# A graph-attention and mixture-of-experts kernel on one core: the last eight tokens per partition split into two parts with gates of their own

## The chip, the cores and the metric

The kernel runs on 1 core of one Trainium2 chip. The metric is the device time of one execution in microseconds (us); less is better.

## What is computed

A 4 x 128 x 32 x 32 image goes through a normalization over channels and a similarity-weighted convolution that is added to it. Its 4096 positions are then tokens of 128 features: layer norm, a graph attention layer over 524288 edges that yields four scores per token, the two best of four experts with softmax weights, and the weighted sum of the experts' outputs added to the token.

```python
x = x + conv(ln_c(x), W, b)              # sim = relu(xn.T @ xn)**2, applied to W @ x + b
t = to_tokens(x); tn = ln_t(t)
h = (tn @ W_gat).reshape(M, HEADS, NUM_EXPERTS)
e = leaky_relu((h * att_src).sum(-1)[src] + (h * att_dst).sum(-1)[dst], 0.2)
ee = exp(e - segment_max(e, dst)[dst])
alpha = ee / (segment_sum(ee, dst)[dst] + 1e-16)
agg = segment_sum(h[src] * alpha[:, :, None], dst).reshape(M, HEADS * NUM_EXPERTS) + b_gat
scores = layernorm(agg, ln_gamma, ln_beta).reshape(M, HEADS, NUM_EXPERTS).mean(1)
topk_s, topk_i = top_k(scores, 2); w = softmax(topk_s)
out = sum over ei of where(topk_i == ei, w, 0).sum(-1)[..., None] * (gelu(tn @ W1[ei] + b1[ei]) @ W2[ei] + b2[ei])
x = from_tokens(t + out)
```

## The kernel before

Token n sits in partition n % 128 at place t = n // 128, so a partition holds T = 32 tokens. They are cut in two ways. Eight chunks j of four tokens (QT = 4) are the unit of the experts, the scaling by gates, the transposes and the stores. Four groups g of eight tokens (GT = 8) are the unit of the edges: GpSimd gathers the features of the edges' sources with 32 indirect DMAs for a group, 128 in all (L601). Of the last group the first 20 gathers serve its upper half (tokens 28 to 31) and the last 12 complete its lower half (tokens 24 to 27), so the upper half's logits can be made earlier. HALF is 4.

Every engine has its order written out by hand and waits on semaphores. ScalarE rearranges gathered features (`relayout`, `relayout_last(u)`, u = 1 the upper half), VectorE makes the logits from them (`logits`, `logits_last`), ScalarE their exponentials (`weights`, `weights_last`), and VectorE sums (`sums`, `sums_last`). All of a group's sums done, the scores of its tokens can be made.

Scores, ranks and gates run per part. `PARTS_OF` has three parts: tokens 0 to 15, 16 to 23 and 24 to 31. For a part, `shares` (VectorE) feeds `finish_exp` (ScalarE), then come `scores` and `ranks` (VectorE), `finish_gate` (ScalarE) and `gates` (VectorE), which raises `s_gate`. The first parts take the inverse square root in `scores` by Newton steps on VectorE; the last part takes it from ScalarE's Sqrt (`last_std`) while VectorE goes on.

With the gates of a part, each of its chunks is scaled: the four experts' outputs in `Y` times four gates, into one of five buffers `acc`. Chunks 0 and 1 (`EARLY_V`) are scaled by VectorE, 2 to 5 (`EARLY`) by ScalarE, a quarter q at a time between its other work, and 6 and 7 (`LATE`) at the end by ScalarE, VectorE (`mix`, which also adds two or three of the four) and GpSimd together. TensorE transposes each chunk by a matmul with the identity, which adds up the experts in PSUM (L848): for four parts 16 matmuls a chunk, each of which stands as two records (passes) in the trace. Ahead of chunk 6 it runs 12 matmuls that nobody reads (L829). VectorE adds the result to `x_sb` (`store`), and SyncE sends it out; the last chunk goes out in two halves.

A branch (`dve.If(full)`) holds a path for inputs that overflow the fixed lists; it isn't taken here.

The order on VectorE from the second part on is the one that the change touches most:

```python
shares(1); scale_early(1); scores(1); ranks(1)
logits_last(1); gates(1); sums_last(1)
store(0); store(1); store(2)
logits_last(0); shares(2); sums_last(0)
scores(2); ranks(2); gates(2)
mix(6); mix(7); store(3) ... store(7)
```

Of the kernel before, what the change touches and what calls it, by code (L numbers as in the profile page):

```python
# [13 lines left out]
P = 128  # L14
BATCH, C, HW = 4, 128, 1024
N = BATCH * HW
T = N // P
# [90 lines left out]
def build(nc, x, conv_w, conv_b, w_gat, att_src, att_dst, b_gat, ln_gamma, ln_beta, w1, b1, w2, b2, edges, out):  # L108
    ctx = ExitStack()
    with ctx:  # L110
# [3 lines left out]
        def sem(name):  # L114
            return ctx.enter_context(nc.semaphore(name))
# [228 lines left out]
        s_mixa = sem("scaled_by_act")  # L344
        s_mixp = sem("scaled_by_pool")
        s_mixv = sem("mixed_by_dve")
# [58 lines left out]
        def gates_of(j):  # L405

            return [t1 > QT * j for _, t1 in PARTS_OF].index(True) + 1

        def scaled_by(act_takes, j):

            if j == LATE[0]:
                return (0, 1) if act_takes else ()
            return (0,) if act_takes else (1,)

        @block.sync
        def _(sp):
# [81 lines left out]
            out_v = out.rearrange("b c h w -> c b (h w)")  # L498
            for j in range(J + 1):
                sp.wait_ge(s_o, j + 1)  # L500
                at, width = (j * CH, CH) if j < J - 1 else ((J - 1) * CH + (j - J + 1) * CH // 2, CH // 2)
                b, n = divmod(at, HW)
                sp.dma_start(out_v[:, b, n:n + width], x_sb[:, at:at + width]).then_inc(s_st, 16)
# [3 lines left out]
        def _(pool):  # L507
# [99 lines left out]
            with pool.If(full):  # L607
# [9 lines left out]
                for k in range(PARTS):  # L617
                    with pool.Fori(0, PT) as i:
# [5 lines left out]
                        nc.gpsimd.sem_inc(s_dfree, 1)  # L624


            for j in LATE[1:]:
                pool.wait_ge(s_gate, gates_of(j))
                pool.wait_ge(s_Y, QT * (j + 1))
                if j >= ACCS:  # L630
                    pool.wait_ge(s_tr, j - ACCS + 1)
                for q in range(QT):
                    t = QT * j + q
                    for e in scaled_by(False, j):
                        last = nc.gpsimd.tensor_scalar(acc[j % ACCS][:, e, q, :], Y[:, t, e * C:(e + 1) * C], gate[:, t, e:e + 1], 0.0, ALU.mult, ALU.add)
                last.then_inc(s_mixp, 1)

        @block.tensor
        def _(pe):
# [181 lines left out]

            for j in range(J):
                parts = {LATE[0]: (0, 1, 2), LATE[1]: (1, 2)}.get(j, range(EXPERTS))
                if j in LATE:
                    if j == LATE[0]:
# [5 lines left out]
                if j in EARLY_V:  # L831
                    pe.wait_ge(s_mixve, j + 1)
                elif j in EARLY:
                    pe.wait_ge(s_mixe, j - EARLY[0] + 1)
                elif j == LATE[1]:
                    pe.wait_ge(s_mixp, 1)
                if j == 2:
                    pe.wait_ge(s_Y, T)
                for q in range(QT):
                    if j == LATE[0]:  # L840
                        pe.wait_ge(s_mixa, q + 1)
                    to = MIX_BANKS[j]
                    if j == J - 1 and q >= QT // 2:

                        pe.wait_ge(s_o, 1)
                        to = MIX_BANKS[0]
                    for i in parts:
                        last = mm(bank[to][:, q * P:(q + 1) * P], acc[j % ACCS][:, i, q, :], ident[:, :], start=(i == parts[0]), stop=(i == parts[-1]))  # L848
                    if j == J - 1 and q == QT // 2 - 1:
                        last.then_inc(s_tr, 1)  # L850
                last.then_inc(s_tr, 1)

        @block.scalar
        def _(act):
# [177 lines left out]
            def last_std():  # L1032
                ts = slice(*PARTS_OF[2])
                act.wait_ge(s_lastvar, 1)
                A(st[0][:, ts], st[1][:, ts], ACT.Sqrt, bias=eps_t[:, :], scale=1.0 / HE).then_inc(s_laststd, 1)

            def scale(j):

                act.wait_ge(s_gate, gates_of(j))
                act.wait_ge(s_Y, QT * (j + 1))  # L1040
                if j >= ACCS:
                    act.wait_ge(s_tr, j - ACCS + 1)
                for q in range(QT):
                    t = QT * j + q
                    for e in scaled_by(True, j):
                        last = A(acc[j % ACCS][:, e, q, :], Y[:, t, e * C:(e + 1) * C], ACT.Copy, scale=gate[:, t, e:e + 1])
                    last.then_inc(s_mixa, 1)
# [76 lines left out]
        def _(dve):  # L1124
# [510 lines left out]
            def store(j):  # L1635
                dve.wait_ge(s_tr, j + 1)
                n = slice(j * CH, (j + 1) * CH)
                if j < J - 1:
                    V.tensor_tensor(x_sb[:, n], x_sb[:, n], bank[MIX_BANKS[j]][:, :], ALU.add).then_inc(s_o, 1)
                    return  # L1640

                for i in range(2):
                    dve.wait_ge(s_tr, j + 1 + i)
                    n = slice(j * CH + i * CH // 2, j * CH + (i + 1) * CH // 2)
                    V.tensor_tensor(x_sb[:, n], x_sb[:, n], bank[MIX_BANKS[0 if i else j]][:, i * CH // 2:(i + 1) * CH // 2], ALU.add).then_inc(s_o, 1)
# [30 lines left out]
            def scores(i):  # L1676
# [20 lines left out]
                chain(V.tensor_tensor(v_agg2, v_agg, v_agg, ALU.mult))  # L1697
                if i == 2:

# [123 lines left out]
            def mix(j):  # L1823

                dve.wait_ge(s_tr, j - ACCS + 1)
                ts = slice(QT * j, QT * (j + 1))
                for e in range(EXPERTS // 2, EXPERTS):
                    step(V.tensor_tensor(acc[j % ACCS][:, e], Y[:, ts, e * C:(e + 1) * C],
                                         gate[:, ts, e:e + 1].to_broadcast([P, QT, C]), ALU.mult))
                dve.wait_ge(s_d, done[0])  # L1830
                both = V.tensor_tensor(acc[j % ACCS][:, 2], acc[j % ACCS][:, 2], acc[j % ACCS][:, 3], ALU.add)  # L1831
                if j == LATE[0]:
                    both.then_inc(s_mixv, 1)
                else:

                    chain(both)
                    dve.wait_ge(s_mixa, 2 * QT)
                    V.tensor_tensor(acc[j % ACCS][:, 2], acc[j % ACCS][:, 2], acc[j % ACCS][:, 0], ALU.add).then_inc(s_mixv, 1)

# [32 lines left out]
            with dve.If(full):  # L1872
                dense_maxima(2)
            shares(2)
            sums_last(0)
            dve.wait_ge(s_d, done[0])
            with dve.If(full):
                dense_sums(2)
# [29 lines left out]
```

## Time and profile before

| | |
|---|---|
| median of 3 runs | 381.12 us (381.11 to 382.78) |
| profiled execution, its own time | 384.83 us |
| its span (first to last instruction) | 383.1 us |
| busy: TensorE, VectorE | 346.6 us (90%), 318.9 us (83%) |
| busy: ScalarE, GpSimd | 229.2 us (60%), 199.6 us (52%) |
| mean granted TensorE clock | 0.982 |

The rows further down are of this one profiled execution. Times are us from the start of the span unless marked ns. In an instruction row, "[1.02 <-PE bank L848]" says that the engine stood idle for 1.02 us before it, until the thing named. PE is TensorE, PEld its weight loads, DVE VectorE, ACT ScalarE, POOL GpSimd, SP SyncE. A granted clock of 1.00 is 2.4 GHz, 0.50 is 1.2 GHz.

### The profile page before, as it was taken

What the parts mean: (1) busy time and instruction counts of PE and PEld (TensorE: products, weight loads), DVE (VectorE), ACT (ScalarE), POOL (GpSimd) and SP (SyncE); (2) the same over time, 40 slices, a digit from 0 to 9 for tenths busy, and PEclk for the clock granted to TensorE, in tenths of its full rate; (3) what the DMA queues carried; (4) which work ended last, traced back from release to release, by engine and by line L of the source; (5) the groups of instructions that cost most, each with busy time, mean ns of one, the idle gap of its engine ahead of it and who ended that gap; (6) DMA issues with size and microseconds to landing.
All of it is one profiled execution on the core that took longest, in us unless ns stands there. A gap on an engine that the chain in (4) does not pass through costs nothing.

```text
span 383.1 us, 6686 instructions
## 1 busy us (share of the span) xinstructions
PE 346.6 (90%) x2066; PEld 233.5 (61%) x2066; DVE 318.9 (83%) x1355; ACT 229.2 (60%) x454; POOL 199.6 (52%) x207
## 2 busy tenths in 40 slices
PE   5889989999999999988999979999799949989945
PEld 3835455656565645445858656976676526579835
DVE  0399999999997899997993997999684959787795
ACT  3377858786868686734260545334636646999640
POOL 3132245464534230212877777787777777776021
PEclk9999999999999999999999999999899997999998
DMA  6950000000038000012011100110012211122003
GB/s 217 419 150 3 0 1 2 1 3 0 0 51 126 3 1 0 2 17 22 8 8 10 10 7 9 9 8 8 9 10 11 8 9 7 9 11 64 29 1 137
DMA packets 14667, 13.38 MB, mean 35 GB/s; under 512 B 8732, under 2 KB 12836, under 8 KB 14247
## 3 DMA queue, kind: packets, MB, share of 16 engines
q1 hardware_dynamic: 10534, 11.64, 10.9%
q0 software_dynamic: 4096, 1.32, 6.1%
q8 instruction: 15, 0.25, 0.3%
q14 instruction: 22, 0.17, 0.2%
HBM read 10.42 MB, written 2.52 MB: 34 GB/s over the span
## 4 chain that ended last, share of the span: by engine, by line
DVE 40%; POOL 35%; issue 12%; PE 6%; DMA 5%; ACT 1%; POOLq 0%; DVEq 0%; SPq 0%
POOL G L601 35%; DVE work L1209 7%; DVE work L1205 6%; DVE work L1147 6%; DVE work L1143 6%; DVE half_k L1143 2%; DVE work L1265 2%; PE bank L848 2%; DMA work<-cold_d 2%; DVE work L1398 1%; PE bank L651 1%; PE bank L666 1%; DVE work L1257 1%; PE bank L659 1%; DMA x_sb<-in_x 1%
## 5 line engine op out<-in xcount | busy, mean ns | idle before, releaser
L601 POOL DMA_INDIRECT G<-feat_d,slot_s x128 | 135.3, 1057 | 46.3 <-issue 38.7
L972 ACT ACTIVATE hid<-bank,b_sb 128x512 f32<-128x512 f32 x64 | 42.6, 691 | 63.1 <-PE bank L708 63.0
L708 PE MATMUL bank<-xc,w_sb 128*128 128x512 f32 (+1 forms) x128 | 62.8, 618 | 10.9 <-ACT hid L972 10.9
L720 PEld LDWEIGHTS bank<-w_sb,hid 128*128 128x128 f32 x512 | 62.2, 196 | 14.2 <-issue 9.6
L764 PE MATMUL bank<-work 128*128 128x512 f32 x128 | 66.4, 601 | 3.2 <-POOL work L542 1.6
L720 PE MATMUL bank<-w_sb,hid 128*128 128x128 f32 x512 | 64.3, 282 | 3.2 <-ACT hid L972 3.2
L936 ACT ACTIVATE work<-bank 128x512 f32<-128x512 f32 x64 | 38.3, 600 | 19.0 <-PE bank L756 18.2
L708 PEld LDWEIGHTS bank<-xc,w_sb 128*128 128x128 f32 x128 | 21.8, 194 | 33.7 <-ACT hid L972 22.0
L941 ACT ACTIVATE work<-work 128x512 f32<-128x512 f32 x64 | 40.1, 628 | 0.0
L1366 DVE TENSOR_SCALAR work<-both_b 128x264 bf16<-128x264 bf16 x192 | 33.3, 348 | 6.9 <-PE bank L730 6.1
L1372 DVE TENSOR_SCALAR work<-both_b 128x264 bf16<-128x264 bf16 x192 | 33.2, 347 | 0.8
L764 PEld LDWEIGHTS bank<-work 128*128 128x128 f32 x128 | 22.0, 189 | 18.4 <-issue 11.2
L548 POOL TENSOR_TENSOR hid<-xc,G 128x512 f32<-128x512 f32 x6 | 7.7, 1284 | 45.5 <-ACT G L901 45.5
L848 PE MATMUL bank<-ident,work 128*128 128x128 f32 x232 | 28.1, 285 | 3.6 <-DVE work L1831 2.8
L848 PEld LDWEIGHTS bank<-ident,work 128*128 128x128 f32 x232 | 27.7, 201 | 4.0 <-DVE work L1831 3.0
L1205 DVE MAX8 work<-work 128x8 f32<-128x128 f32 x128 | 29.6, 281 | 0.0
L1209 DVE MATCH_REPLACE8 work<-work 128x128 f32<-128x128 f32 x96 | 25.8, 277 | 0.0
L756 PE MATMUL bank<-work 128*128 128x512 f16 x64 | 24.2, 379 | 0.0
L754 PE MATMUL bank<-work 128*128 128x512 f16 x64 | 24.2, 379 | 0.0
L755 PE MATMUL bank<-work 128*128 128x512 f16 x64 | 24.2, 379 | 0.0
L730 PE MATMUL bank<-work 128*128 128x128 bf16 x396 | 23.9, 221 | 0.3 <-DVE work L1372 0.3
L1143 DVE MAX8 work<-work 128x8 f32<-128x192 f32 (+3 forms) x76 | 23.6, 350 | 0.6
(241 smaller groups left out, 581.0 us busy)
## 6 DMA issues: line engine op xcount, KB each, us to landing
work<-in_L_ffn_edge_index SPq DMA_DIRECT2D x2, 2048.0 KB, 12.9
x_sb<-in_x SPq DMA_DIRECT2D x4, 512.0 KB, 13.7
G<-feat_d,slot_s POOLq DMA_INDIRECT x128, 2.9
out<-x_sb SPq DMA_DIRECT2D x7, 256.0 KB, 2.2
work<-cold_d SPq DMA_DIRECT2D x8, 192.0 KB, 4.9
w_sb<-in_L_ffn_W SPq DMA_DIRECT2D x1, 512.0 KB
w_sb<-in_L_ffn_W SPq DMA_DIRECT2D x2, 256.0 KB
feat_d<-F SPq DMA_DIRECT2D x1, 280.0 KB, 7.0
```

The source lines that it names most:

```text
L601: pool.indirect_dma_start(out=G[:, g * S + i, :], out_offset=None, in_=feat_d[:, :], in_offset=bass.IndirectOffsetOnAxis(ap=slot_s[:, g, i ...
L708: mm(bank[f][:, :], w1_sb[:, e, f * P:(f + 1) * P], xc[:, bass.ds(j * CH, CH)], start=True, stop=True).then_inc(s_hid, 1)
L720: last = mm(bank[2 + q][:, (e - 1) * C:e * C], hid[:, (e - 1) % 2, f, q * P:(q + 1) * P], w2_sb[:, e - 1, f, :], start=False, stop=(e == E ...
L764: mm(bank[B_OUT + k2 % 2][:, :], tT[:, b * MT + m2, :], sim2[:, (i - LAG) % 4, :], start=(m2 == 0), stop=(m2 == MT - 1)).then_inc(s_out, 1)
L848: last = mm(bank[to][:, q * P:(q + 1) * P], acc[j % ACCS][:, i, q, :], ident[:, :], start=(i == parts[0]), stop=(i == parts[-1]))
L936: A(relu_b[:, i % 2, :], bank[i % 2][:, :], ACT.Relu, scale=1.0 / UNIT ** 2).then_inc(s_relu, 1)
L941: A(sim2[:, (i - 1) % 4, :], relu_b[:, (i - 1) % 2, :], ACT.Square).then_inc(s_R, 1)
L972: A(hid[:, e % 2, f, :], bank[f][:, :], ACT.Gelu, bias=b1_sb[:, e, f:f + 1]).then_inc(s_gelu, 1)
L1143: at[n] = step(V.max(outs[n][:, TAKE * r:TAKE * (r + 1)], values[n]))
L1205: at[n] = step(V.max(outs[n], chunks[n]))
L1209: at[n] = step(V.match_replace(chunks[n], outs[n], chunks[n], -2 * EMPTY))
L1366: pause(j, V.tensor_scalar(plane(oh_lo, j), values(lo_b, r), float(j), None, ALU.is_equal))
```

## The change

The last part is split: tokens 28 to 31 (the last group's upper half, chunk 7) become a third part, tokens 24 to 27 (chunk 6) a fourth. The third part's shares, scores, ranks and gates are put on VectorE between `sums_last(1)` and `logits_last(0)`, with the first three stores spread among them. Chunk 7 is scaled by ScalarE like the other early ones, and transposed and stored before chunk 6. Chunk 6 alone is late; ScalarE scales two of its experts and VectorE mixes the other two. VectorE scales chunk 2 in ScalarE's place, and chunks 0 and 1 earlier than before. GpSimd scales nothing any more, and the 12 matmuls ahead of the late chunk are gone. Scaling on ScalarE moves up by one chunk: chunk 3 is where 2 was, 4 where 3 was. How the one-hot planes are made is as it was.

```diff
-PARTS_OF = [(0, 2 * GT), (2 * GT, 3 * GT), (3 * GT, T)]
-EARLY_V = range(2)
-EARLY = range(2, 6)
-LATE = range(3 * GT // (CH // P), J)
+PARTS_OF = [(0, 2 * GT), (2 * GT, 3 * GT), (3 * GT + HALF, T), (3 * GT, 3 * GT + HALF)]
+EARLY_V = range(3)
+EARLY = (3, 4, 5, 7)
+LATE = (6,)
+MIXED = (*EARLY_V, *EARLY, *LATE)
...
         def _(pool):
...
-            for j in LATE[1:]:
-                pool.wait_ge(s_gate, gates_of(j))
-                pool.wait_ge(s_Y, QT * (j + 1))
...
-                        last = nc.gpsimd.tensor_scalar(acc[j % ACCS][:, e, q, :], Y[:, t, e * C:(e + 1) * C], gate[:, t, e:e + 1], 0.0, ALU.mult, ALU.add)
-                last.then_inc(s_mixp, 1)
...
         def _(pe):
...
-            for j in range(J):
-                parts = {LATE[0]: (0, 1, 2), LATE[1]: (1, 2)}.get(j, range(EXPERTS))
-                if j in LATE:
-                    if j == LATE[0]:
-                        pe.wait_ge(s_lastvar, 1)
-                        for _ in range(12):
-                            mm(bank[MIX_BANKS[J - 1]][:, 0:P], ident[:, :], ident[:, :], start=True, stop=True)
-                    pe.wait_ge(s_mixv, LATE.index(j) + 1)
+            for n, j in enumerate(MIXED):
+                late = j in LATE
+                parts = range(EXPERTS - 1) if late else range(EXPERTS)
+                if late:
+                    pe.wait_ge(s_mixv, 1)
+                    pe.wait_ge(s_o, 1)
...
         def _(act):
...
             hidden(6, 2, 3)
-            scale_early(2, 0)
             weights(2)
             hidden(6, 3, EXPERTS)
             hidden(7, 0, 1)
             outputs(6)
-            scale_early(2, 1)
+            scale_early(3, 0)
             hidden(7, 1, 2)
-            scale_early(2, 2)
+            scale_early(3, 1)
             finish_exp(1)
             hidden(7, 2, 3)
-            scale_early(2, 3)
+            scale_early(3, 2)
             hidden(7, 3, EXPERTS)
-            scale_early(3, 0)
+            scale_early(3, 3)
             relayout_last(1)
             outputs(7)
             finish_gate(1)
-            scale_early(3, 1)
+            scale_early(4, 0)
             weights_last(1)
-            scale_early(3, 2)
-            scale_early(3, 3)
-            scale_early(4, 0)
             scale_early(4, 1)
             scale_early(4, 2)
+            finish_exp(2)
             scale_early(4, 3)
             scale_early(5, 0)
+            scale_early(5, 1)
+            finish_gate(2)
+            scale_early(5, 2)
+            scale_early(5, 3)
             relayout_last(0)
-            scale_early(5, 1)
-            scale_early(5, 2)
+            scale_early(7, 0)
+            scale_early(7, 1)
             weights_last(0)
-            finish_exp(2)
-            scale_early(5, 3)
+            finish_exp(3)
+            scale_early(7, 2)
+            scale_early(7, 3)
             last_std()
-            finish_gate(2)
+            finish_gate(3)
             for j in LATE:
                 scale(j)
...
         def _(dve):
...
             scores(0)
             ranks(0)
             gates(0)
+            scale_early(0)
+            scale_early(1)
             logits(2)
-            scale_early(0)
+            scale_early(2)
             sums(2)
...
             shares(1)
-            scale_early(1)
             scores(1)
             ranks(1)
             logits_last(1)
             gates(1)
             sums_last(1)
+            dve.wait_ge(s_d, done[0])
+            with dve.If(full):
+                dense_results(2)
+            shares(2)
             store(0)
+            scores(2)
+            ranks(2)
+            gates(2)
             store(1)
             store(2)
             dve.wait_ge(s_d, done[0])
             logits_last(0)
             with dve.If(full):
-                dense_maxima(2)
-            shares(2)
+                dense_maxima(3)
+            shares(3)
             sums_last(0)
...
-            scores(2)
-            ranks(2)
-            gates(2)
-            dve.wait_ge(s_gate, 3)
+            scores(3)
+            ranks(3)
+            gates(3)
+            dve.wait_ge(s_gate, 4)
             for j in LATE:
                 mix(j)
-            for j in range(3, J):
+            for j in MIXED[3:]:
                 store(j)
```

## Rows read from the trace of the kernel before

**Rows 1.** The page's part 4, the chain that ended last, by engine

```profile
DVE 40%; POOL 35%; issue 12%; PE 6%; DMA 5%; ACT 1%; POOLq 0%; DVEq 0%; SPq 0%
```

**Rows 2.** Chain that ended last, in order of time: start us, us, what

```profile
352.13 2.94 DMA G<-feat_d,slot_s
355.10 0.64 ACT by_feat L980
```

**Rows 3.** Timeline, VectorE around the last logits: start us, us, line, operation, count

```profile
352.49 0.69 DVE L1639 TENSOR_TENSOR x_sb<-x_sb,bank 128x512 f32<-128x512 f32 x1 [1.02 <-PE bank L848]
355.83 0.49 DVE L1491 TENSOR_TENSOR zl<-by_feat,AD 128x320 f32<-128x320 f32 x1 [2.65 <-ACT by_feat L980]
```

**Rows 4.** Timeline, VectorE: first part, 16 tokens; scores begin, gates begin

```profile
297.86 0.27 DVE L1683 TENSOR_TENSOR th<-th,denb 128x64 f32<-128x64 f32 x1
...
309.27 0.23 DVE L1748 SCALAR_TENSOR_TENSOR gate<-th,gate 128x64 f32<-128x64 f32 x1
```

**Rows 5.** Timeline, VectorE: second part; scores, ranks, `logits_last(1)`, gates, sums, stores begin

```profile
334.16 0.21 DVE L1683 TENSOR_TENSOR th<-th,denb 128x32 f32<-128x32 f32 x1 [1.55 <-ACT th L1025]
...
341.46 0.28 DVE L1736 TENSOR_TENSOR prod<-sc 128x128 f32<-128x128 f32 x1
...
342.76 0.49 DVE L1491 TENSOR_TENSOR zl<-by_feat,AD 128x320 f32<-128x320 f32 x1
...
345.26 0.18 DVE L1748 SCALAR_TENSOR_TENSOR gate<-th,gate 128x32 f32<-128x32 f32 x1
...
346.11 0.49 DVE L1504 TENSOR_REDUCE denb<-zl 128x16 f32<-128x320 f32 x1
...
350.19 1.27 DVE L1639 TENSOR_TENSOR x_sb<-x_sb,bank 128x512 f32<-128x512 f32 x2
```

**Rows 6.** Timeline, VectorE: last part; scores and the first mix begin, its addition

```profile
363.43 0.22 DVE L1683 TENSOR_TENSOR th<-th,denb 128x32 f32<-128x32 f32 x1 [0.24 <-DVE numb L1515]
...
370.56 1.29 DVE L1828 TENSOR_TENSOR work<-work,gate 128x512 f32<-128x512 f32 x2
371.88 0.69 DVE L1831 TENSOR_TENSOR work<-work 128x512 f32<-128x512 f32 x1
```

**Rows 7.** Timeline, VectorE: end of the first gates, `logits(2)`, a scaling, `shares(1)`

```profile
310.07 0.22 DVE L1751 TENSOR_TENSOR gate<-gate,st 128x64 f32<-128x64 f32 x1
314.29 0.89 DVE L1475 TENSOR_TENSOR zl<-by_feat,AD 128x320 f32<-128x320 f32 x2 [4.00 <-ACT by_feat L980]
...
318.60 2.53 DVE L1820 TENSOR_TENSOR work<-work,gate 128x512 f32<-128x512 f32 x4
...
329.60 0.22 DVE L1671 TENSOR_TENSOR th<-th,mb 128x32 f32<-128x32 f32 x1 [0.74 <-DVE numb L1528]
```

**Rows 8.** Timeline, ScalarE: exponentials of group 2 and the upper half, a run of scalings

```profile
319.30 0.74 ACT L999 ACTIVATE zl<-zl 128x640 f32<-128x640 f32 x1
...
345.62 0.45 ACT L1015 ACTIVATE zl<-zl 128x320 f32<-128x320 f32 x1
345.98 8.28 ACT L1008 ACTIVATE work<-work,gate 128x128 f32<-128x128 f32 x28
```

**Rows 9.** Timeline, TensorE: first matmul after idle, early transposes, late ones

```profile
316.31 3.78 PE L708 MATMUL bank<-xc,w_sb 128*128 x4 [5.97 <-ACT hid L972]
...
341.57 18.03 PE L848 MATMUL bank<-ident,work 128*128 128x128 f32 x160
...
372.63 6.26 PE L848 MATMUL bank<-ident,work 128*128 128x128 f32 x40 [2.82 <-DVE work L1831]
```

**Rows 10.** Table by stretch, TensorE: stretch, busy us (count), granted clock, DMA, GB/s

```profile
321.00:322.00 1.00, 1.00 (x10) 0.87 0.12 10
...
375.50:376.00 0.50, 0.50 (x5) 0.63 0.00 0
```

**Rows 11.** Timeline, VectorE: stores of chunks 3 to 6, the last half

```profile
375.35 2.48 DVE L1639 TENSOR_TENSOR x_sb<-x_sb,bank 128x512 f32<-128x512 f32 x4
...
378.93 0.42 DVE L1645 TENSOR_TENSOR x_sb<-x_sb,bank 128x256 f32<-128x256 f32 x1 [0.40 <-PE bank L848]
```

More of the change, by code:

```diff
@@ L405, in gates_of @@
         def gates_of(j):
-            return [t1 > QT * j for _, t1 in PARTS_OF].index(True) + 1
-        def scaled_by(act_takes, j):
-            if j == LATE[0]:
-                return (0, 1) if act_takes else ()
-            return (0,) if act_takes else (1,)
+            return [t0 <= QT * j < t1 for t0, t1 in PARTS_OF].index(True) + 1
         @block.sync
@@ L498, in _ @@
             out_v = out.rearrange("b c h w -> c b (h w)")
-            for j in range(J + 1):
-                sp.wait_ge(s_o, j + 1)
-                at, width = (j * CH, CH) if j < J - 1 else ((J - 1) * CH + (j - J + 1) * CH // 2, CH // 2)
+            halves = [(LATE[0] * CH, CH // 2), (LATE[0] * CH + CH // 2, CH // 2)]
+            for i, (at, width) in enumerate([(j * CH, CH) for j in MIXED[:-1]] + halves):
+                sp.wait_ge(s_o, i + 1)
                 b, n = divmod(at, HW)
@@ L624, in _ @@
                         nc.gpsimd.sem_inc(s_dfree, 1)
-            for j in LATE[1:]:
-                pool.wait_ge(s_gate, gates_of(j))
-                pool.wait_ge(s_Y, QT * (j + 1))
[L630 to L634, printed above, removed]
-                        last = nc.gpsimd.tensor_scalar(acc[j % ACCS][:, e, q, :], Y[:, t, e * C:(e + 1) * C], gate[:, t, e:e + 1], 0.0, ALU.mult, ALU.add)
-                last.then_inc(s_mixp, 1)
         @block.tensor
@@ L819, in _ @@
                 experts(j)
-            for j in range(J):
-                parts = {LATE[0]: (0, 1, 2), LATE[1]: (1, 2)}.get(j, range(EXPERTS))
-                if j in LATE:
-                    if j == LATE[0]:
-                        pe.wait_ge(s_lastvar, 1)
-                        for _ in range(12):
-                            mm(bank[MIX_BANKS[J - 1]][:, 0:P], ident[:, :], ident[:, :], start=True, stop=True)
-                    pe.wait_ge(s_mixv, LATE.index(j) + 1)
-                if j in EARLY_V:
+            for n, j in enumerate(MIXED):
[4 more added lines that the diff above has]
+                    pe.wait_ge(s_o, 1)
+                elif j in EARLY_V:
                     pe.wait_ge(s_mixve, j + 1)
[L833 to L836, printed above, removed]
+                else:
+                    pe.wait_ge(s_mixe, EARLY.index(j) + 1)
                 if j == 2:
@@ L839, in _ @@
                 for q in range(QT):
-                    if j == LATE[0]:
+                    if late:
                         pe.wait_ge(s_mixa, q + 1)
[L842 to L846, printed above, removed]
+                    to = MIX_BANKS[0] if late and q >= QT // 2 else MIX_BANKS[j]
                     for i in parts:
                         last = mm(bank[to][:, q * P:(q + 1) * P], acc[j % ACCS][:, i, q, :], ident[:, :], start=(i == parts[0]), stop=(i == parts[-1]))
-                    if j == J - 1 and q == QT // 2 - 1:
+                    if late and q == QT // 2 - 1:
                         last.then_inc(s_tr, 1)
@@ L1032, in last_std @@
             def last_std():
-                ts = slice(*PARTS_OF[2])
+                ts = slice(*PARTS_OF[3])
                 act.wait_ge(s_lastvar, 1)
@@ L1044, in scale @@
                     t = QT * j + q
-                    for e in scaled_by(True, j):
+                    for e in (0, 1):
                         last = A(acc[j % ACCS][:, e, q, :], Y[:, t, e * C:(e + 1) * C], ACT.Copy, scale=gate[:, t, e:e + 1])
@@ L1635, in store @@
             def store(j):
-                dve.wait_ge(s_tr, j + 1)
-                n = slice(j * CH, (j + 1) * CH)
-                if j < J - 1:
+                at = MIXED.index(j) + 1
+                if j not in LATE:
+                    dve.wait_ge(s_tr, at)
+                    n = slice(j * CH, (j + 1) * CH)
                     V.tensor_tensor(x_sb[:, n], x_sb[:, n], bank[MIX_BANKS[j]][:, :], ALU.add).then_inc(s_o, 1)
@@ L1642, in store @@
                 for i in range(2):
-                    dve.wait_ge(s_tr, j + 1 + i)
+                    dve.wait_ge(s_tr, at + i)
                     n = slice(j * CH + i * CH // 2, j * CH + (i + 1) * CH // 2)
@@ L1697, in scores @@
                 chain(V.tensor_tensor(v_agg2, v_agg, v_agg, ALU.mult))
-                if i == 2:
+                if i == 3:
                     V.tensor_reduce(s1, v_agg2, AX.X, ALU.add).then_inc(s_lastvar, 1)
@@ L1830, in mix @@
                 dve.wait_ge(s_d, done[0])
[L1831 to L1838, printed above, removed]
+                V.tensor_tensor(acc[j % ACCS][:, 2], acc[j % ACCS][:, 2], acc[j % ACCS][:, 3], ALU.add).then_inc(s_mixv, 1)
             dve.wait_ge(s_d, done[0])
```

3 lines of the change are left out of this document (1 added, 2 removed).

## The prediction

> **What bounds the kernel now.** I read the shares by engine of the chain that ended last first: VectorE and GpSimd hold 40% and 35% of it, TensorE 6% [rows 1]. In order of time that chain runs through GpSimd's gathers without a break until the last one, issued at 352.13, has landed 2.94 us later; ScalarE rearranges what came (`relayout_last(0)`, 0.64 us) and VectorE begins the last logits at 355.83 [rows 2, 3]. Up to there the gathers set the time. VectorE had 1.02 and 2.65 us idle ahead of the last logits, 3.67 us together [rows 3]. From there on nothing comes from memory: last logits, sums, scores, ranks and gates of 8 tokens per partition follow on VectorE, then two mixes, the transposes on TensorE, the stores. The last store begins at 378.93 [rows 11], 23.1 us after the last logits began. So the change is worth what it takes from these 23.1 us, less whatever it delays their beginning by. It can hide 3.67 us of VectorE work ahead of the last logits, and no more.
>
> **The price of a part of 4 tokens.** No part of 4 tokens is in the trace, but one of 16 and one of 8 run the same instructions. Scores and ranks of 16 tokens take from 297.86 to 309.27, 11.41 us [rows 4]; those of 8 from 334.16 to 342.76, 8.60 us [rows 5]. Halving the tokens saved 2.81 us; if the price is a fixed one per instruction plus one per token, halving again saves half as much, 1.40, and 4 tokens cost 7.2 us. The gates of 8 take 0.85 us [rows 5], those of 4 about 0.8. The shares are three instructions of about 0.2 us that overlap a little [rows 7], 0.45. Sum of the new part: 0.45 + 7.2 + 0.8 = 8.45 us. Bounds for it: the 9.9 of 8 tokens (0.48 + 8.60 + 0.85), and half of that, 5.0.
>
> **What moves ahead of it.** VectorE now scales chunks 0 and 1 between the first gates and `logits(2)`, where it stood idle for 4.00 us. One such scaling takes 2.53 us [rows 7]: from the end of the first gates (310.29) two end at 315.35, and `logits(2)` begins there and not at 314.29. Its 4.31 us (to 318.60) then end at 319.66. The exponential of ScalarE that waits for it ran at 319.30, behind a scaling of chunk 2 that is gone from there [rows 8]; it now runs at about 319.7, and the hidden layers behind it on ScalarE, and `finish_exp(1)` behind those, shift by 0.4 us. Chunk 2's scaling on VectorE lies beside that exponential, and what it and the others push back ends in the 1.55 us of idle before 334.16 and the place that the old `scale_early(1)` left [rows 5]. So the second part starts 0.4 us later; I allow 0 to 0.9.
>
> **A new wait.** ScalarE used to scale a quarter of chunk 3, a chunk of the first part, before the exponential of the last group's upper half (`weights_last(1)`), which ran at 345.62 [rows 8]. Now it scales a quarter of chunk 4 there, and chunk 4 belongs to the second part: ScalarE must wait for `gates(1)`, which end at 346.11 + 0.4 = 346.5. Four copies at 0.296 us each (8.28 us for 28 [rows 8]) make 1.18, so the exponential runs at 347.7, 2.1 us later. Queued behind it on ScalarE is all later scaling; on VectorE `sums_last(1)`, which began at 346.11, waits until 348.2. Those sums end at 350.19 + 2.1 = 352.3.
>
> **VectorE to the last logits.** After the sums comes a new untaken branch. One like it cost 0.74 us of idle time before 329.60 [rows 7]; before the last scores only 0.24 [rows 6]. I take 0.74, since its place is that of the former: 353.0. Shares to 353.45. `store(0)`, half of 1.27 us for two [rows 5], to 354.1 covers ScalarE's exponential of the new part. Scores and ranks to 361.3, gates to 362.1, the other two stores to 363.4. On ScalarE, `finish_gate(2)` waits for the end of the scores, one `ranks` earlier (1.30 us for 8 tokens [rows 5], about 1.0 for 4): 360.3. Its exponential takes some 0.25, the eight copies of chunk 5 behind it 2.37, and only then comes `relayout_last(0)` with 0.63: 363.6. The last logits begin 0.1 after that, as before [rows 2, 3], at 363.7 and not at 355.83: **7.9 us later**. The gathers no longer end the wait; I find nothing that moves them, and they would have 8 us to spare.
>
> **What the tail gives back.** Logits and sums keep their size. Scores, ranks and gates took from 363.43 to 370.56, 7.13 us [rows 6]; with 4 tokens they lose 1.40 and 0.05, leaving 5.68. So the first mix begins at 370.56 + 7.9 - 1.45 = 377.0. It ends 2.0 us later, as before (to 372.57 [rows 6]), at 379.0. The second mix, GpSimd's scaling and 16 of the 40 passes of the last two chunks are gone: chunk 7 is scaled by ScalarE while VectorE is in the sums, and transposed then. What is left on TensorE are 24 passes (12 transposes of two).
>
> Their price hangs on the clock. At the full clock 160 passes took 18.03 us, 0.1127 each [rows 9]; at half the clock I estimate 0.225. The last passes began at 372.63 at half the clock although 24 filler matmuls ran shortly before, and the full clock came back about 375.87: 0.63 granted in the half microsecond from 375.5 is 0.13 us at full [rows 9, 10]. So 24 passes took 3.24 us for 14.4 of them and 9.6 x 0.1127 = 1.08 for the rest: 4.3 us. The fillers are gone. ScalarE ends chunk 7 at about 369.4 (logits to 366.3, two exponentials 0.7, eight copies 2.4), its transposes take 32 passes, 3.6 us, to 373.0, and TensorE stands idle for 6 us; I take the same 4.3. Bounds: 2.7 with the clock never down; 5.4 with all 24 at half.
>
> The row of an idle stretch as long says more. After 5.97 us idle, TensorE began at 316.31 and the full clock returned only at about 321.26 [rows 9, 10], 4.95 us later: 22 passes at half and 2 at full would be 5.2 us. The Trainium skill (TensorE: Matmul & The Clock Gate, section "HAM oscillation — how this bites in real kernels") states the rule that speaks against dropping the fillers: a pause in TensorE's work lets the clock fall back, and what comes next starts at the low one. By the rule the trace agrees, and with the long row the sum is 0.9 us larger; that is a rival below, since the two rows differ only in how soon the clock returned.
>
> The last passes end at 379.06 + 4.3 = 383.36. The four stores of chunks 3, 4, 5 and 7 (0.62 each, 2.48 for four [rows 11]) run on VectorE from 379.0 to 381.5, under the transposes; they cost nothing while the passes take over 2.9 us. The last half store begins at 383.4, before at 378.93 [rows 11]: **+4.5 us**. It is as large as before, and its way out is taken as unchanged.
>
> **The sum.** +7.9 (start of the last logits) - 1.45 (smaller last part) - 2.0 (one mix and one chunk less behind the gates) = +4.5 us on the profiled execution, whose span is 383.1 us and whose own time is 384.83. The runs shown have a median of 381.12, 3.7 lower; I carry over the difference: 385.6 us. The bounds together: the shift of 0.4 by -0.4 to +0.5, the branch by -0.5, the clock by -1.5 (then the stores bound the end, 381.9) to +1.1, which makes 383.5 to 387.
>
> **Rivals.**
> *The clock stays down longer.* The passes take 5.2 us: 386.5. For it the idle stretch before 316.31; against it the return at 375.87.
> *The part is paid by its tokens.* Then 4 tokens cost half of 8: the ScalarE path to the last logits gets 2.75 shorter and the last part 2.1, and 4.5 - 2.75 - 2.1 = -0.35: 380.8, not slower. It decides from a price of about 0.53 of the 8-token part on; I have 0.85. Against it stand 11.41 and 8.60 us; a TENSOR_TENSOR on 128 elements takes 0.28 us and on 64 still 0.22 [rows 5, 7]. The Trainium skill (VectorE: DVE Perf Modes, section "The TRN2 errata") says that SBUF-source instructions pay a fixed cost each; these durations agree.
> *The gathers remain last.* If the new part fitted ahead of 355.83, only the gain of the tail would be left: -1.45 - 2.0, 377.7. Its place is the idle time before the last logits; it decides where the added work is under 3.67 + 3.45 = 7.1 us. For it that those idle 3.67 us exist; against it 8.45 of added work, 0.74 of branch, and 2.1 of wait.
> *The wait for `gates(1)` and the branch cost nothing.* Then 1.7 and 0.5 fall away: 383.4. For it that ScalarE has slack elsewhere; against it the order of its queue, in which chunk 4 stands ahead of the exponential.
>
> **Chances.** Forecast 0.66, the clock down longer 0.14, wait and branch free 0.10, paid by tokens 0.05, gathers last 0.05. The measurement can tell about 0.5%, 1.9 us, from no change. Slower by more: the first two and half of the third, whose time lies at that bound, 0.85. Within it: most of paid by tokens and the other half of the third, 0.09. Faster by more: 0.06. The range 383.3 to 387.0 holds the forecast with its bounds, the longer low clock, and about half of the third rival.
>
> **What would show it.** In the changed kernel: the last logits at about 363.7, with no idle time that a gather ends before them; the exponential of the upper half at 347.7 behind a wait of ScalarE for `gates(1)`; 7.2 us for scores and ranks of the new part; `relayout_last(0)` started late by ScalarE's own queue; granted clock near 0.5 when the last 24 passes begin. I am wrong if a 4-token part costs under 5 us, or if the last logits begin before 360.

## The result, and the profile after

The changed kernel took 385.38 us (median of 7, 385.11 to 385.77) and the kernel before 382.78 in the same comparison: a ratio of 1.0071, 95% interval 1.0049 to 1.0093. Repeated on another chip the ratio was 1.0106 (1.0076 to 1.0137). It is slower, by 2.7 us here; 4.5 us had been forecast, on a base of 381.12.

The traces begin their gathers anywhere from 176.6 to 179.1 us (two of the kernel before at 179.05 and 176.64), after a start in which nothing was changed, and the times of one and the same kernel spread by some 2 us. So traces are compared below from an instruction that all of them have, the first one of the second part's scores (334.16 in the first trace of the kernel before), to the end of the span. From there the kernel before took 48.94 us (334.16 to 383.1).

The chain of the changed kernel by engine; GpSimd had 35% of it [rows 1]:

```profile
DVE 53%; POOL 18%; issue 9%; DMA 8%; ACT 6%; PE 5%; SPq 1%; DVEq 0%; POOLq 0%; ACTq 0%
```

VectorE in the changed kernel (start us, us, line, operation; in brackets the idle time ahead of it), to be read against [rows 3, 5, 6, 11]:

```profile
332.45 0.21 DVE L1662 TENSOR_TENSOR th<-th,denb 128x32 f32<-128x32 f32 x1 [3.90 <-ACT th L1001]
...
344.21 0.19 DVE L1730 TENSOR_TENSOR gate<-gate,st 128x32 f32<-128x32 f32 x1
346.10 0.49 DVE L1482 TENSOR_REDUCE denb<-zl 128x16 f32<-128x320 f32 x1 [1.70 <-ACT zl L991]
...
350.51 0.19 DVE L1650 TENSOR_TENSOR th<-th,mb 128x16 f32<-128x16 f32 x1 [0.25 <-DVE numb L1493]
...
351.55 0.18 DVE L1662 TENSOR_TENSOR th<-th,denb 128x16 f32<-128x16 f32 x1
...
358.52 0.17 DVE L1727 SCALAR_TENSOR_TENSOR gate<-th,gate 128x16 f32<-128x16 f32 x1
...
360.85 0.49 DVE L1469 TENSOR_TENSOR zl<-by_feat,AD 128x320 f32<-128x320 f32 x1 [0.34 <-ACT by_feat L956]
...
374.11 1.29 DVE L1807 TENSOR_TENSOR work<-work,gate 128x512 f32<-128x512 f32 x2
...
380.76 0.42 DVE L1624 TENSOR_TENSOR x_sb<-x_sb,bank 128x256 f32<-128x256 f32 x1 [1.19 <-PE bank L824]
```

The last logits begin at 360.85, and the idle time ahead of them is 0.34 us where it was 3.67. The gathers, whose last was issued at 349.36, don't end it any more. What ends it is ScalarE's own order: it waits for the new part's scores, takes their exponential, makes eight copies of chunk 5, and only then rearranges the gathered features:

```profile
357.67 0.22 ACT L1006 ACTIVATE gate<-gate 128x16 f32<-128x16 f32 x1 [2.89 <-DVE gate L1704]
357.79 2.43 ACT L984 ACTIVATE work<-work,gate 128x128 f32<-128x128 f32 x8
360.12 0.62 ACT L956 ACTIVATE by_feat<-G 128x240 f32<-128x240 f32 x1
```

VectorE's own stores end at about 360.5, so both ways are nearly equally long.

From the second part's scores on, the stages stand like this (us after that instruction, worked out from the rows):

| | before [rows 3, 5, 6, 11] | changed | difference |
|---|---|---|---|
| last logits begin | 21.67 | 28.40 | +6.73 |
| first mix begins | 36.40 | 41.66 | +5.26 |
| last store begins | 44.77 | 48.31 | +3.54 |
| end of the span | 48.94 | 51.05 | +2.11 |

A second trace of each gives 21.59, 36.31, 44.78, 48.81 before and 28.37, 41.62, 48.68, 51.40 changed. So 6.7 us are lost up to the last logits, and the tail gives 4.2 to 4.6 back, in three pieces: 1.5 up to the first mix, 1.4 to 1.7 from there to the last store, and 1.3 to 1.4 behind it.

TensorE's passes of the last chunk, and a table by stretch (busy us and count, granted clock, DMA share, GB/s):

```profile
376.19 4.54 PE L824 MATMUL bank<-ident,work 128*128 128x128 f32 x24 [5.86 <-DVE work L1810]
```

```profile
376.50:377.00 0.50, 0.50 (x4) 0.50 0.00 0
...
379.50:380.00 0.50, 0.50 (x7) 0.96 1.02 381
```

They began at half clock (0.50 granted) after 5.86 us of idle time, and the full clock returned about 379.5. In the second trace of the changed kernel the same 24 passes took 4.95 us.

### The profile page after: what moved, and what is told of

Its sections match the earlier page's. It is cut to its first block, busy times and chain, and to the rows that moved or that the text cites. A ratio compares the mean times of both kernels' runs of the same rounds, so it can differ in the third digit from the quotient of the medians.

```text
span 383.5 us, 6710 instructions
## 1 busy us (share of the span) xinstructions
PE 347.5 (91%) x2058; PEld 233.3 (61%) x2058; DVE 324.2 (85%) x1397; ACT 228.4 (60%) x452; POOL 195.4 (51%) x203
## 4 chain that ended last, share of the span: by engine, by line
DVE 53%; POOL 18%; issue 9%; DMA 8%; ACT 6%; PE 5%; SPq 1%; DVEq 0%; POOLq 0%; ACTq 0%
POOL G L597 18%; DVE work L1187 7%; DVE work L1183 6%; DVE work L1125 6%; DVE work L1121 6%; DMA work<-in_L_ffn_edge_index 4%; DVE half_k L1121 2%; DVE work L1243 2%; PE bank L704 1%; ACT work L984 1%; DMA work<-cold_d 1%; DVE work L1376 1%; PE bank L824 1%; DVE work L1799 1%; DVE work L1235 1%
## 5 line engine op out<-in xcount | busy, mean ns | idle before, releaser
L704 PEld LDWEIGHTS bank<-w_sb,hid 128*128 128x128 f32 x512 | 64.5, 202 | 16.4 <-issue 10.4
L704 PE MATMUL bank<-w_sb,hid 128*128 128x128 f32 x512 | 66.6, 288 | 5.1 <-ACT hid L948 5.1
L748 PE MATMUL bank<-work 128*128 128x512 f32 x128 | 67.5, 611 | 3.5 <-POOL work L538 1.9
L692 PE MATMUL bank<-xc,w_sb 128*128 128x512 f32 (+1 forms) x128 | 63.6, 625 | 7.0 <-ACT hid L948 7.0
L824 PE MATMUL bank<-ident,work 128*128 128x128 f32 x248 | 30.2, 286 | 10.7 <-DVE work L1810 5.9
L824 PEld LDWEIGHTS bank<-ident,work 128*128 128x128 f32 x248 | 29.6, 201 | 11.3 <-DVE work L1810 6.0
L738 PE MATMUL bank<-work 128*128 128x512 f16 x64 | 24.5, 383 | 0.0
L740 PE MATMUL bank<-work 128*128 128x512 f16 x64 | 24.5, 383 | 0.0
L739 PE MATMUL bank<-work 128*128 128x512 f16 x64 | 24.5, 383 | 0.0
```

Of the source, the lines that this page charges most:

```text
L692: mm(bank[f][:, :], w1_sb[:, e, f * P:(f + 1) * P], xc[:, bass.ds(j * CH, CH)], start=True, stop=True).then_inc(s_hid, 1)
L704: last = mm(bank[2 + q][:, (e - 1) * C:e * C], hid[:, (e - 1) % 2, f, q * P:(q + 1) * P], w2_sb[:, e - 1, f, :], start=False, stop=(e == E ...
L748: mm(bank[B_OUT + k2 % 2][:, :], tT[:, b * MT + m2, :], sim2[:, (i - LAG) % 4, :], start=(m2 == 0), stop=(m2 == MT - 1)).then_inc(s_out, 1)
```

## Experiments

**Both kernels once more.** No edit.

> The kernel before, unchanged, for a second trace. In the first trace of it the first gather was issued at 179.05 us, in the changed kernel's at 176.80, though nothing ahead of it was changed. Theory A (that distance is a start that varies from one execution to the next): the gathers begin anywhere from 176 to 179.5 here, and the last logits follow the last gather by about 3.7 us, as before. Rival (the change itself made the early stages faster): 179.05 again. In the time: the same as before, within 0.5%.

> The changed kernel, unchanged, on the chip on which the next three run, as their common base and for a second trace. Expected as in its first trace: last logits about 184 us after the first gather's issue, 1.6 us granted at half clock or more in the last passes, 385.2 us where the gathers begin at about 176.8, up to 2 us more where they begin later.

Measured: the kernel before at 383.33 us, ratio to itself 1.0005 (0.998 to 1.0031). In its second trace the gathers begin at 176.64, VectorE's wait and the last logits stand as in the first:

```profile
330.99 0.22 DVE L1683 TENSOR_TENSOR th<-th,denb 128x32 f32<-128x32 f32 x1 [1.57 <-ACT th L1025]
...
352.58 0.49 DVE L1491 TENSOR_TENSOR zl<-by_feat,AD 128x320 f32<-128x320 f32 x1 [2.57 <-ACT by_feat L980]
```

In the repeat on the other chip the changed kernel took 386.53 us and the kernel before 381.94. The changed kernel's second trace begins its gathers at 178.37 and has the last logits 184.0 us later, as expected. The 2.3 us between the two first traces are a start that varies, and not the change.

**The new part left out.**

```diff
-            shares(2)
+            V.memset(gate[:, PARTS_OF[2][0]:PARTS_OF[2][1], :], 0.25).then_inc(s_gate, 1)
             store(0)
-            scores(2)
-            ranks(2)
-            gates(2)
...
-            finish_exp(2)
...
-            finish_gate(2)
```

The lines left out lower the counts that others wait for. The kernel leaves out the gates of tokens 28 to 31; chunk 7 is scaled by 0.25 in their place.

> The changed kernel with the new part's shares, scores, ranks and gates left out (chunk 7 is scaled by a constant 0.25 in their place, so that chunk's output is not the reference's); all else stands. Theory A (the new part lies on the path to the last logits with its whole price): the last logits begin about 6 us earlier, where ScalarE's queue of scalings then holds them, and the time is 6 us lower than the changed kernel's: 379.3, below the kernel before. Rival (the last logits wait for the gathers or the end is bound elsewhere): at most 1 us lower.

Measured: 380.15 us, ratio to before 0.9939 (0.9917 to 0.9961), 6.4 us below the changed kernel's 386.53 on the same chip. VectorE:

```profile
334.33 0.21 DVE L1660 TENSOR_TENSOR th<-th,denb 128x32 f32<-128x32 f32 x1 [3.89 <-ACT th L1001]
...
356.75 0.49 DVE L1467 TENSOR_TENSOR zl<-by_feat,AD 128x320 f32<-128x320 f32 x1 [2.44 <-ACT by_feat L956]
...
370.02 1.29 DVE L1805 TENSOR_TENSOR work<-work,gate 128x512 f32<-128x512 f32 x2
```

The last logits begin 22.42 us after the shared instruction, 6.0 earlier than with the part, the end comes at 44.77, 6.3 to 6.6 earlier. So the part lies on the path, with 6.0 of the 8.1 us that it takes on VectorE (0.44 for shares, 6.97 for scores and ranks, 0.71 for gates); the rest comes back as idle time, since VectorE waits for gathered features again (2.44 us). The expectation that ScalarE's scalings would hold the last logits missed there. Without the part's work the rest of the change would be 2.3 us (0.61% of 381.94) below the kernel before.

**Two of three Newton steps of the new part left out.**

```diff
-                    for k in range(NEWTON):
+                    for k in range(1 if i == 2 else NEWTON):
```

> The changed kernel with two of the three Newton steps of the new part left out (six instructions of about 0.2 us; the inverse square root of tokens 28 to 31 is then less exact). Theory A (each us of VectorE work ahead of the last logits is a us of the end): 1.2 us lower than the changed kernel on the same chip. Rival (price by tokens, or covered by other waits): under 0.3 us, since the six instructions work on 4 elements each.

Measured: 385.64 us, ratio 1.0099 (1.0062 to 1.0137), which is 0.9 us below the changed kernel on the same chip, and on this spread says nothing about 1 us. The trace does: last logits at 27.23 and the first mix at 40.48 after the shared instruction, 1.2 earlier than in the changed kernel. So six instructions on four elements each cost 0.2 us each on the path. The end (50.56) moved by 0.5 to 0.8 only, because the last 24 passes took 5.28 us in this execution, at half clock:

```profile
375.39 5.28 PE L824 MATMUL bank<-ident,work 128*128 128x128 f32 x24 [4.08 <-DVE work L1810]
```

**The exponential ahead of the new wait.**

```diff
-            scale_early(4, 0)
             weights_last(1)
+            scale_early(4, 0)
```

> The changed kernel with one pair swapped on ScalarE: the upper half's exponential (weights_last(1)) goes ahead of the quarter of chunk 4 that waits for gates(1). Theory A (every us of wait or work on VectorE ahead of the last logits is a us of the end): the 1.70 us of idle time before the upper half's sums falls away, and the time is 1.7 us lower than the changed kernel's 385.4: 383.7. Rival (the last logits are held by ScalarE's own queue of scalings, so VectorE's wait is covered): no change, 385.4.

Measured: 385.83 us, ratio 1.0082 (1.0051 to 1.0113); its executions lie between 383.39 and 386.57, too wide for 1.7 us. In the trace the idle time of 1.70 us is gone and the last logits begin 26.53 us after the shared instruction, 1.84 to 1.87 earlier; the end comes at 49.06, 2.0 to 2.3 earlier. By this trace the wait for `gates(1)` lay on the path with its whole length; the timed runs don't show it.

**The new part behind the last logits.**

```diff
             shares(2)
             store(0)
-            scores(2)
-            ranks(2)
-            gates(2)
             store(1)
             store(2)
             logits_last(0)
+            scores(2)
+            ranks(2)
+            gates(2)
```

On ScalarE (left out here) `relayout_last(0)` and `weights_last(0)` go ahead of `finish_gate(2)`.

> The changed kernel with the new part's scores, ranks and gates put behind the last logits instead of ahead of them, and all three stores ahead; ScalarE's order follows. Nothing is left out. Theory A' (the amount of VectorE work between the gathers and the end sets the time, its place doesn't matter): the last logits begin at about 353 and not at 360.9, but the sums behind them wait for the new part, and only about 0.5 us of idle time is saved: 384.9. Rival (it is the late beginning of the last logits that costs): the time falls by several us, to 378 to 381.

Measured: 386.04 us, ratio 1.0095 (1.0062 to 1.0127). VectorE:

```profile
332.83 0.22 DVE L1662 TENSOR_TENSOR th<-th,denb 128x32 f32<-128x32 f32 x1 [3.91 <-ACT th L1001]
...
355.69 0.49 DVE L1469 TENSOR_TENSOR zl<-by_feat,AD 128x320 f32<-128x320 f32 x1 [2.56 <-ACT by_feat L956]
...
376.52 1.29 DVE L1807 TENSOR_TENSOR work<-work,gate 128x512 f32<-128x512 f32 x2
```

The last logits begin 5.5 us earlier (22.86), the first mix 2.0 us later (43.69), and the end comes at 51.67, 0.3 to 0.6 later. The rival falls: an early beginning of the last logits is worth nothing by itself. The expectation of 384.9 missed too, since VectorE now waits 2.56 us for the gathers with the part's work still ahead of it. What counts is VectorE's work and idle time together up to the mix. By the first mix the place that the change chose for the part is the better one of the two; the times don't separate them (1.0095 against 1.0071 and 1.0106).

**Fillers ahead of the last chunk.**

```diff
                 if late:
+                    pe.wait_ge(s_lastvar, 1)
+                    for _ in range(20):
+                        mm(bank[MIX_BANKS[j]][:, 0:P], ident[:, :], ident[:, :], start=True, stop=True)
                     pe.wait_ge(s_mixv, 1)
```

> The changed kernel with 20 matmuls that nobody reads put back on TensorE ahead of the last chunk, begun when the last variance is ready, so that it hardly stands idle before the last 24 passes. Theory A (the low clock costs up to 1.8 us of the passes): granted clock 1.0 in the last passes, 24 passes in 2.7 us and not 4.54, and the time 1.0 to 1.5 us lower, where the stores or their way out take over: 384.2. Rival (the clock falls all the same, or the fillers hold the passes up): 385.4 or more.

Measured: 385.01 us, ratio 1.0065 (1.0035 to 1.0094). The last passes ran at full clock:

```profile
371.86 4.63 PE L812 MATMUL bank<-ident 128*128 128x128 f32 x40
376.33 2.87 PE L827 MATMUL bank<-ident,work 128*128 128x128 f32 x24
```

From the shared instruction the first mix stands as in the changed kernel (41.63), the last store begins at 46.68, 1.6 to 2.0 earlier, and the end comes at 49.65, 1.4 to 1.75 earlier. In these traces the low clock of the last chunk had that price. The times don't show it: 384.2 was expected, and the ratio of 1.0065 is not clear of the changed kernel's 1.0071 and 1.0106.

**The kernel before without its fillers.**

```diff
-                    if j == LATE[0]:
-                        pe.wait_ge(s_lastvar, 1)
-                        for _ in range(12):
-                            mm(bank[MIX_BANKS[J - 1]][:, 0:P], ident[:, :], ident[:, :], start=True, stop=True)
```

> The kernel before without its 12 filler matmuls, nothing else changed. In both traces of the kernel before SyncE waits 1.5 us at the very end for TensorE's sequencer, after the last store has landed; in the changed kernel it waits 0.2 us. Theory A (that wait belongs to TensorE's longer instruction list, and the fillers buy no clock here, since the last 40 passes began at half clock in spite of them): the wait shrinks to 0.2 us, the passes stay within 0.5 us of 6.3, and the time is about 1.2 us lower than before. Rival (the fillers shorten the time at half clock, and the wait at the end has another cause): the passes take 1 to 2.5 us longer, the wait stays, and the time is 1 to 2 us higher.

Measured: 383.56 us, ratio 1.0014 (0.9985 to 1.0042), the same. The last 40 passes take 6.43 us instead of 6.26 [rows 9], so the 12 fillers bought 0.2 us. That half of theory A holds, and the rival's falls. SyncE's wait at the end stays (1.4 us), so the other half of theory A falls, that the wait belongs to TensorE's instructions. The cause of the wait was open.

**GpSimd's late scalings put back into the changed kernel.**

```diff
+            pool.wait_ge(s_gate, 4)
+            pool.wait_ge(s_tr, 7)
+            for q in range(QT):
+                t = QT * LATE[0] + q
+                nc.gpsimd.tensor_scalar(acc[0][:, 1, q, :], Y[:, t, C:2 * C], gate[:, t, 1:2], 0.0, ALU.mult, ALU.add)
```

> The changed kernel with four scalings on GpSimd at the very end put back (of chunk 6, into a buffer that nobody reads any more). It asks for the cause of the 1.5 us that SyncE waits at the end of the kernel before, with and without its fillers, and of which the changed kernel keeps 0.2. Theory A (the wait is for GpSimd's end after its late scalings): the wait is about 1.5 us again and the way from the last store to the end is 4.0 us and not 2.7. Rival (the cause lies on TensorE's side, as the name in the trace says): 0.2 and 2.7 us, as in the changed kernel.

Measured: 388.46 us, ratio 1.0147 (1.0107 to 1.0188). Waits of SyncE's queue (us in total, times, longest) in the kernel before (its second trace), in the changed kernel, and in this one:

```profile
SPq L110 <- PEq L110: 1.5, 1, 1.5
```

```profile
SPq L112 <- PEq L112: 0.2, 1, 0.2
```

```profile
SPq L112 <- PEq L112: 2.1, 1, 2.1
```

The wait comes back with GpSimd's scalings, although the trace puts it down to TensorE's sequencer. The last store begins at 48.19, within the changed kernel's 48.31 and 48.68, and the end comes at 52.76 instead of 51.05 to 51.40, 4.57 us after the last store began. GpSimd's late scalings in this kernel, in the kernel before (second trace), and in it without fillers:

```profile
376.18 2.89 POOL L626 TENSOR_SCALAR work<-work,gate 128x128 f32<-128x128 f32 x4 [23.64 <-DVE gate L1736]
```

```profile
367.38 4.26 POOL L635 TENSOR_SCALAR work<-work,gate 128x128 f32<-128x128 f32 x4 [17.48 <-DVE gate L1751]
```

```profile
369.71 4.26 POOL L635 TENSOR_SCALAR work<-work,gate 128x128 f32<-128x128 f32 x4 [17.55 <-DVE gate L1746]
```

From the end of these scalings to the end of the span (387.2, 379.8, 382.1) it is 8.1, 8.2 and 8.1 us. So the wait comes with GpSimd's scalings, and in the kernel before they held the end about 1.3 us (1.5 less 0.2) beyond what the last store needs.

**All removable costs out.** The new part takes its inverse square root from ScalarE's Sqrt, the exponential goes first, the last rearrangement goes ahead of chunk 5's scalings, and fillers stand ahead of the last chunk.

```diff
-                if i == 3:
+                if i >= 2:
...
+            weights_last(1)
             scale_early(4, 0)
-            weights_last(1)
             scale_early(4, 1)
             scale_early(4, 2)
             finish_exp(2)
             scale_early(4, 3)
+            last_std(2)
+            finish_gate(2)
+            relayout_last(0)
             scale_early(5, 0)
             scale_early(5, 1)
-            finish_gate(2)
             scale_early(5, 2)
+            weights_last(0)
+            finish_exp(3)
             scale_early(5, 3)
-            relayout_last(0)
...
                 if late:
+                    pe.wait_ge(s_lastvar, 2)
+                    for _ in range(12):
+                        mm(bank[MIX_BANKS[j]][:, 0:P], ident[:, :], ident[:, :], start=True, stop=True)
```

> The changed kernel with the three removable costs taken out: the upper half's exponential ahead of the scaling that waits for gates(1) (1.7 us), the new part's inverse square root from ScalarE's Sqrt instead of 12 small VectorE instructions (about 2 us), ScalarE's last rearrangement ahead of chunk 5's scalings (0.3 us), and 12 filler matmuls ahead of the last chunk (1.2 us at the end). Nothing is left out. Theory A: these add up, the last logits begin at about 357, and the time is about 5 us lower than the changed kernel's: 380.2, and below the kernel before. Rival (one limit takes the place of another, as ScalarE's table loads or the way out): 382 to 384.

Measured: 381.63 us, ratio 0.9976 (0.995 to 1.0001): 4.9 us below the changed kernel's 386.53 on the same chip, and level with the kernel before, where 380.2 was expected. The last logits begin 24.04 us after the shared instruction, 4.3 earlier than in the changed kernel, with no idle time ahead of them. The end comes at 46.77, 4.3 to 4.6 earlier. But the fillers ran on past the mix, from 372.96 to 375.64, where the last chunk was ready at 373.93.

**The same with no fillers, and with 7.** The edit is the count of 12: none (the wait ahead of them goes too), then 7.

> The version with all three costs taken out, without its 12 fillers: there TensorE came straight from chunk 7's transposes (they ended at 372.96) and the fillers ran until 375.6 while the last chunk was ready at 373.9. Theory A (the fillers held up the last 24 passes by 1.7 us): passes directly behind the mix at full clock, the last store 1.7 us earlier from the mix on, the end 1.3 us earlier, since the way out of the stores takes over; 380.2 where that version had 381.6, and faster than before. Rival (the end is bound by the stores' way out already): no change.

> The version with the three costs taken out and 7 fillers, where 12 ran too long and none let the clock fall 1.3 us into the last passes. Theory A (the last passes at full clock save 1.3 us, the stores' way out takes over): fillers end before the mix, the last 24 passes take 2.8 us, the last store begins 4.8 us after the mix begins, the time is about 1.2 us lower than the 381.8 of the version without fillers: 380.6. Rival (their phase to the clock changes from run to run, so nothing is gained on the median): 381.5 to 382.

Measured with none: 381.77 us, ratio 0.997 (0.9945 to 0.9994); end at 46.86. The passes began at once, and lost the clock on the way:

```profile
374.22 4.58 PE L824 MATMUL bank<-ident,work 128*128 128x128 f32 x24 [2.56 <-DVE work L1811]
```

```profile
375.00:376.00 1.00, 1.00 (x8) 0.58 0.38 143
```

So the expectation of 380.2 missed: what the fillers held up, the clock took. With 7: 380.25 us, ratio 0.9951 (0.992 to 0.9982), 0.5% faster than the kernel before, by an interval that overlaps the one without fillers. The trace tells them apart: the passes begin at 372.63, half a microsecond behind the mix (it ends at 372.11), they run at full clock, and the end comes at 45.63:

```profile
371.06 1.73 PE L812 MATMUL bank<-ident 128*128 128x128 f32 x14
372.63 2.84 PE L827 MATMUL bank<-ident,work 128*128 128x128 f32 x24
```

## Why the prediction came out as it did

*What bounds.* The gathers up to the last logits, 3.67 us of cover: as read. Once the part stands ahead of them, its chain on VectorE and the order of ScalarE behind its scores set the time; leaving it out (6.3 us) shows it, and ScalarE's late rearrangement ends the last 0.34 us, as forecast. The last logits begin 184.0 us after the first gather; 363.7 less 179.05, 184.65, had been forecast. The tail was misread, see below.

*The price of a 4-token part.* Scores and ranks were put at 7.2 us and took 6.97 (351.55 to 358.52); with shares (0.44) and gates (0.71) the part takes 8.1 of the 8.45 forecast. A price per token is refuted: half of 8.60 would be 4.3, and the six Newton instructions cost their full 1.2 us.

*The front.* A shift of 0.4 us was forecast between the gathers and the second part's scores. From the first gather's issue it is 155.11 and 154.35 us before and 155.65 and 155.63 changed: 0.9 on the mean, at the upper bound given, with a spread of 0.8 in one kernel alone. All other versions have the order of one of the two up to there. With them it is 154.35 to 155.11 in three traces (mean 154.74) and 154.45 to 156.26 in eleven (mean 155.49): 0.75 us, inside the bounds, and single traces overlap. No run isolates it.

*The new wait.* 1.7 us of idle time was forecast (348.2 less 346.5) and 1.70 stands in the trace; taking it out gave 1.84 to 1.87 at the last logits of one trace.

*The branch.* 0.74 us was the choice and 0.24 the other row; it took 0.25 (no run takes the branch out). This term was mis-sized by 0.5, and with the 0.2 of the scores it makes nearly all of the difference between the 7.5 us forecast from the second part's scores to the last logits (7.9 less 0.4) and the 6.7 measured.

*The last part.* 1.45 us forecast, 1.47 measured (6.73 less 5.26).

*The last passes.* 4.3 us forecast, 4.54 and 4.95 measured in two traces; 5.28 in the version with two Newton steps fewer shows that the rival's 5.2 was possible too, and fillers show the price of the low clock, 1.4 to 1.75 us at the end. Dropping the old fillers cost nothing that shows: without them the kernel before takes the same time (1.0014). The Trainium skill's rule (TensorE: Matmul & The Clock Gate, section "HAM oscillation — how this bites in real kernels"), that work behind a pause starts at the low clock, agrees with the changed kernel, where the pause was 5.86 us.

*The step that failed* is "its way out is taken as unchanged", and with it GpSimd's scaling as a step that costs nothing either way. From the last store's begin to the end of the span it is 4.17 us before (383.1 less 378.93) and 2.74 changed (383.5 less 380.76). The prediction took the old 4.17 for the stores' way to memory. 1.3 us of it were SyncE waiting at the end behind GpSimd, whose scalings the change removed; putting them back brings the wait back. I had read the chain of waits, which ends in the last store, and not the waits of SyncE after it. The wait stands in the first trace of the kernel before too:

```profile
SPq L110 <- PEq L110: 1.5, 1, 1.5
```

Together: 0.9 + 6.73 - 1.47 - 1.72 - 1.43 = 3.0 us on the traces, of 4.5 forecast; 2.7 and about 4 us in the two timed comparisons (1.0106 of 381.94). Up to the begin of the last store it is 4.4 of 4.5, but by misses that cancel: the front took 0.5 more, branch and scores 0.7 less, and the tail up to the last store gave 0.3 less back. That the forecast 385.6 lies so near the measured 385.38 is in good part luck of the base: the 381.12 of the first runs is 1.7 lower than the median of the comparison, and from 382.78 the same 4.5 us would have led to 387.3, above the range. The bounds listed for the sum add up to 383.2 and 387.2, not to 383.5 and 387, and those of the part's price (5.0 and 9.9) are not among them.

*The rivals.* "The gathers remain last" is refuted by the 0.34 us of idle time, "paid by its tokens" by the Newton steps, "wait and branch cost nothing" in its larger half by the 1.70 us.

## What to carry to other kernels

Before work is put into an engine's idle time, add up the price of all its instructions at the size that they will have: here an already short chain of dependent small instructions still cost four fifths for half the data (8.60 us for 8 tokens, 6.97 for 4), and the gap was 3.67 us wide. When a step is moved in a hand-written order, check which semaphore the step now standing in its old place waits for. And read the waits at the very end of the program: an engine that finished its last instruction early can still be what the end waits for.

## What was not expected of the hardware

GpSimd's end: after its last elementwise instruction late in the kernel the span went on for 8.1 to 8.2 us, in three kernels with different last stores, and the trace named TensorE's sequencer for the wait. Why it takes so long wasn't tried.

TensorE's clock also fell in the middle of a burst: after 2.56 us of idle time the passes began at the full clock (1.00 granted until 375.0) and the table by stretch shows 0.58 for 375 to 376 and 0.50 from 376 to 378, while TensorE was busy throughout. With 7 fillers, up to the first of these passes, it stayed at 1.00; with the 12 fillers of the kernel before, which ended 2.8 us ahead of the passes, these began at 0.50.
